# Two stacked recurrences on one core: the first network placed in fewer halves of a round, the second layer 16 steps behind the first in place of 18

**Profile.** How to read it: one execution, slowest core, us unless ns; L and a number is a source line. 1 busy time by engine, 2 the same in 40 slices (tenths; PEclk the granted TensorE clock), 3 DMA queues, 4 the chain that set the end, 5 groups by cost and what they waited for, 6 DMA issues and landing times.

```text
span 360.6 us, 15203 instructions
## 1 busy us (share of the span) xinstructions
PE 303.3 (84%) x5743; PEld 258.5 (72%) x5743; DVE 272.8 (76%) x1576; ACT 201.0 (56%) x859; POOL 144.3 (40%) x608
## 2 busy tenths in 40 slices
PE   5456889999899999999999999998999999765541
PEld 4344678878797878787888888787978887654431
DVE  3468677788888888878888888888888888776353
ACT  3423344466666666665666565666665665644343
POOL 2142325353535354444445354535353444422220
DMA  3300000000000000000000000000000000000000
GB/s 87 88 13 4 9 3 9 4 9 5 12 9 2 16 6 16 5 16 2 19 4 17 2 18 4 17 4 9 10 5 17 9 5 9 4 10 0 10 3 15
DMA packets 7858, 4.55 MB, mean 13 GB/s; under 512 B 2639, under 2 KB 7272, under 8 KB 7784
## 3 DMA queue, kind: packets, MB, share of 16 engines
q1 hardware_dynamic: 7624, 3.31, 3.4%
q10 hardware_dynamic: 160, 0.27, 0.2%
HBM read 2.52 MB, written 1.05 MB: 10 GB/s over the span
## 4 chain that ended last, share of the span: by engine, by line
DVE 38%; PE 31%; ACT 16%; issue 6%; POOL 6%; SPq 2%; DMA 1%; ACTq 0%; DVEq 0%; POOLq 0%
PE pre L497 19%; DVE mixed L929 9%; DVE gates L936 6%; ACT cell_tanh L705 5%; PE pre L473 5%; ACT gates L701 5%; DVE h_high L942 4%; DVE inner L1031 3%; ACT relus L713 2%; PE ps_a L512 2%; ACT pre L696 2%; POOL rstd L418 2%; DVE gate_v L977 2%; DVE seg L973 1%; DVE seg L969 1%
## 5 line engine op out<-in xcount | busy, mean ns | idle before, releaser
L497 PEld LDWEIGHTS pre<-h_high,whb 128*128 128x128 bf16 x3048 | 117.4, 108 | 60.0 <-DVE h_high L942 47.9
L497 PE MATMUL pre<-h_high,whb 128*128 128x16 f16 x3048 | 127.3, 177 | 28.6 <-DVE h_high L942 26.3
L390 POOL TENSOR_TENSOR h_now<-mixed,cell_tanh 128x16 f32<-128x16 f32 x256 | 57.0, 223 | 157.6 <-ACT cell_tanh L705 157.1
L497 PE MATMUL pre<-h_low,whb 128*128 128x16 f16 x2032 | 95.0, 176 | 8.3 <-POOL h_low L393 8.2
L705 ACT ACTIVATE cell_tanh<-gates 128x16 f32<-128x16 f32 x256 | 55.0, 215 | 80.1 <-DVE gates L936 73.8
L473 PE MATMUL pre<-x_t,wx 128*128 128x128 f32 x256 | 95.6, 485 | 1.0 <-ACT wx L671 0.6
L929 DVE SCALAR_TENSOR_TENSOR mixed<-gates 128x48 f32<-128x48 f32 x256 | 57.1, 223 | 47.9 <-ACT gates L701 43.4
L701 ACT ACTIVATE gates<-pre 128x64 f32<-128x64 f32 x256 | 55.6, 217 | 61.3 <-PE pre L497 56.0
L497 PEld LDWEIGHTS pre<-h_low,whb 128*128 128x128 bf16 x2032 | 75.2, 105 | 14.5 <-POOL h_low L393 9.7
L393 POOL TENSOR_TENSOR h_low<-h_now,h_high 128x16 f16<-128x16 f32 x256 | 57.6, 225 | 36.9 <-POOL h_now L390 0.4
L473 PEld LDWEIGHTS pre<-x_t,wx 128*128 128x128 f32 x256 | 63.7, 313 | 1.4 <-issue 0.7
(11 more groups left out here) (162 smaller groups left out, 305.8 us busy)
## 6 DMA issues: line engine op xcount, KB each, us to landing
x_tok<-in_x SPq DMA_DIRECT2D x16, 64.0 KB
out_x<-o_tok SPq DMA_DIRECT2D x16, 64.0 KB
wh<-in_L_cond_Wh SPq DMA_DIRECT2D x2, 256.0 KB, 3.2
wx<-in_L_cond_Wx ACTq DMA_DIRECT2D x1, 256.0 KB, 3.6
wx<-in_L_cond_Wx SPq DMA_DIRECT2D x1, 256.0 KB, 4.1
beta<-in_L_ffn_norm_beta SPq DMA_DIRECT2D x1, 64.0 KB, 3.1
gamma<-in_L_ffn_norm_gamma SPq DMA_DIRECT2D x1, 64.0 KB, 3.7
win<-in_L_ffn_Win SPq DMA_DIRECT2D x2, 32.0 KB
```

Of the source, the lines that this page charges most:

```text
L390: nc.gpsimd.tensor_tensor(h_now[l][:, :], mixed[l][:, 0], cell_tanh[l][:, :], ALU.mult).then_inc(h_ready[l], 1)
L497: mm = pe.matmul(pre[l][p][:, q, s], whb[l][:, wp, g * D:(g + 1) * D], h_part_of(l, was, part, before), start=False, stop=True, skip_group ...
```

**Timings so far.**

| what | value |
|---|---|
| time, median of 3 | 359.2 us (358.9 to 359.51) |
| profiled execution | 362.4 us, span 360.6 us |
| TensorE (PE) busy | 303.3 us, 84% |
| VectorE (DVE) busy | 272.8 us, 76% |
| ScalarE (ACT) busy | 201.0 us, 56% |
| GpSimd (POOL) busy | 144.3 us, 40% |
| chain that ended last | DVE 38%, PE 31%, ACT 16%, issue 6%, POOL 6% |
| granted TensorE clock, mean | 1.00 of full speed |

**Reference program.**

```python
# x: (16, 128, 128); both layers
preact = x_t @ Wx + b + prev_h @ Wh          # 4 gates of 128
i, f, o, g = split(preact); next_c = sigmoid(f) * prev_c + sigmoid(i) * tanh(g)
next_h = sigmoid(o) * tanh(next_c)

# layer 0's network: a cluster, then a tile of 8 in it, by largest calibrated gate
cluster_idx = argmax(calibrate(h @ cluster_sigs.T))
tile_idx = cluster_idx * 8 + argmax(calibrate(h @ sigs.T)[cluster_idx])
comp = tanh(gelu(h @ compress_w1 + compress_b1) @ compress_w2 + compress_b2)
mag = relu(comp @ spline_w1[tile_idx] + b1[tile_idx]) @ spline_w2[tile_idx] + b2[tile_idx]
x1 = x + layernorm(h + mag * directions[tile_idx] * output_scale) * gamma + beta

# layer 1's network, h being layer 1's recurrence over x1
s = h @ Win + bin
out = x1 + (sum_over_16(relu(s * W1 + b1) * W2) + b2) @ Wout + bout
```

**Change tried.** The second layer starts at step 0 of round r+2 in place of step 2. Layer 0's routing lies in halves 1 to 5 (it was 1 to 7), its spline in 8 to 11 (it was 9 to 12); the products, turns and copies that belong to them move with them. The four input products of layer 1 lie in halves 13, 14, 15 and 16 in place of 15, 17, 18 and 19; the second network's sums and its output keep their places.

```diff
-LAG1 = 2
+LAG1 = 0
...
-ROUTE_AT = [(1, 1), (1, 2), (1, 3), (2, 0), (2, 1), (2, 2), (2, 3), (3, 0), (3, 1), (3, 2), (3, 3), (4, 0), (4, 1),
-            (4, 2), (5, 0), (5, 1), (5, 1), (5, 2), (6, 0), (6, 1), (6, 1), (6, 2), (7, 0), (7, 1), (7, 1)]
-SPLINE_AT = [(9, 1), (9, 2), (9, 3), (10, 0), (10, 1), (10, 2), (11, 1), (12, 0), (12, 1)]
-AGGREGATE_AT = 11
+ROUTE_AT = [(1, 1), (1, 2), (1, 3), (2, 0), (2, 1), (2, 1), (2, 2), (2, 3), (3, 0), (3, 1), (3, 1), (3, 2), (3, 3),
+            (4, 0), (4, 1), (4, 1), (4, 2), (4, 3), (5, 0), (5, 1), (5, 1), (5, 2), (5, 3), (6, 0), (6, 1)]
+SPLINE_AT = [(8, 0), (8, 1), (8, 2), (8, 3), (9, 0), (9, 1), (10, 1), (10, 2), (11, 1)]
+AGGREGATE_AT = 10
...
-L1_X_AT = [15, 17, 18, 19]
-TURN_H_AT = [6, 7]
+L1_X_AT = [13, 14, 15, 16]
+TURN_H_AT = [5, 6]
 FFN1_END_AT, TURN_X_AT, FFN1_IN_AT = 4, 5, [6, 7]
-TURN_TILE_AT, GATHER_AT, TURN_X1_AT = 8, 9, 14
+TURN_TILE_AT, GATHER_AT, TURN_X1_AT = 6, 7, 12
...
-H_TOK_AT, TILE_T_AT, SPLINE_ROW_AT, X1_T_AT = (8, 0), (8, 0), (9, 0), (14, 0)
+H_TOK_AT, TILE_T_AT, SPLINE_ROW_AT, X1_T_AT = (6, 0), (6, 1), (7, 1), (12, 0)
...
-TILE_AT, RSTD_AT, KEEP_AT, X_BETA_AT = (7, 0), (11, 0), (8, 1), (10, 1)
+TILE_AT, RSTD_AT, KEEP_AT, X_BETA_AT = (6, 0), (10, 1), (8, 1), (11, 1)
```

**After the run.** The edit cost 10.7% of the run time.

The changed kernel takes 397.76 us (397.72 to 397.77, 4 runs) against 359.28 us: 38.5 us more, ratio 1.107 (95% interval 1.105 to 1.109). The profiled execution took 397.77 us with a span of 396.0 us.

What follows compares the result with a forecast made beforehand. No one engine was taken to set the whole round: TensorE and VectorE bound different stretches. From 359.2 us, -4.1, +0.6 and +2.0 at the ends and +10.5 for the rounds gave 368.2 us, range 356.5 to 377.

Steps and rivals of the forecast that it cites:

- The ends: First and last rounds, outside the fourteen full ones: step count falls from 146 to 144, -1.5 us alone.
- Two single steps fewer: At the end, two steps of the second layer alone, 2.06 us each, go: -4.1 us.
- two double steps more: At the start, two early steps become double ones, 0.3 us more each: +0.6 us.
- an uncovered end: After the last recurrence step, the last chunk's three sums, product with wout and output add now follow: +2.0 us.
- The rounds: The fourteen full rounds decide: +0.75 us a round, +10.5 us in all.
- Routing: Halves 1 to 3: five operations a half instead of four keep VectorE busy, so the halves shorten by only a part.
- Input products: Three second-layer products, 0.63 us each, go from halves 1 to 3 to 13, 14 and 0: about +1.9 us.
- the turn of x1: It leaves half 14, taking 0.3 us off the cost of the moved input products.
- Tile choice: TensorE meets it three quarters of a half sooner after VectorE makes it, so it waits there; no separate size.
- Light halves 8 to 10: Halves 8 and 9, now light, were to return part of TensorE's wait at the tile choice; no separate size.
- the earlier variance: With the light halves, it was to return part of TensorE's wait at the tile choice; no separate size.
- The rival: Freed halves shorten as much as halves 13 to 0 lengthen, only the ends count: about 357.7 us; faster given 0.22.

**Why the prediction was right in direction and wrong in size.**

The forecast was 368.2 us, slower, with a range up to 377; the kernel takes 397.76 us. The main cause, shown by undoing parts: packing layer 0's network into fewer halves costs about 24.6 us by itself. With that alone, products and lag as before, the kernel took 385.54 us against 360.97. About half of it is the denser routing on VectorE, which took 12.1 us when it was changed alone. Moving the input products of the second layer to halves 13 to 16 adds 13.75 us on top (399.29 against 385.54 us), and the shorter lag gives 1.5 us back.

**The ends: right.** Two single steps fewer, two double steps more and an uncovered end were forecast as -1.5 us. The changed kernel lies 1.5 us below the one that differs from it in the lag alone (397.76 against 399.29 us, two occasions). One kernel can differ by up to 2.2 us between occasions (359.28 and 361.45 us for the kernel before), but the traces of these two bear it out: from the first to the last chunk's routing both take 320.9 us, and what lies behind is 45.2 us in the changed kernel against 46.8. Behind the last recurrence step, chunk 15's network used to start after 0.4 us, which the output add took. Now three sums and a product stand there too, and it starts 2.56 us after the last h (384.46 to 387.02 us): 2.2 us more, where 2.0 were forecast.

**The rounds: the term that failed.** It was put at +0.75 us a round, and measured +2.35 between the two traces. The forecast took a round of before as 18.94 us; from half 1 to half 1 it is 19.15 us on average, which makes no difference to the sum. It priced the input products at 1.9 less 0.3 us, so it counted on 0.85 us of net return from the halves before them, without a number for any part of it. These halves lost 1.5 us instead, since one loss had the wrong sign and another had no number:

- *Routing.* The forecast said that the halves freed of input products "can shorten by only a part". They got longer: halves 1 to 5 went from 5.92 to 6.64 us. With the routing's places alone changed, products left where they were, they took 6.66 us and the kernel 12.1 us more than before. Five operations moved into these halves from halves 6 and 7, which stayed at 2.08 us against 2.06. So each costs about 0.14 us where it went (0.72 / 5) and nothing comes back where it left. Adding the three products to those halves or taking them out changed nothing there (6.71 and 6.72 us). The chain of waits of the kernel before already ran mostly through VectorE there, beside a TensorE that was busy for 3.82 of 3.82 us:

```profile
219.98 0.22 DVE seg L969
220.20 0.14 DVE mixed L929
220.34 0.07 DVE seg L971
220.41 0.15 DVE gates L936
220.56 0.26 DVE inner L1031
```

- *Input products.* Forecast: 1.9 us a round in halves 13 to 0, and 0.3 off for the turn of x1. Moving the products alone cost 0.95 us a round (4.46 to 5.41) and 13.75 us in all. Between the kernel before and the changed one, where the turn leaves too, TensorE's own time over these halves went from 4.58 to 5.73 us, 1.15 in place of 1.6. The mechanism holds, and the size was too large. Of the added products one stands next to another input product and takes 0.50 us more, one 0.63, one 0.55: 1.68 us, not 1.9. And TensorE's full busy time still had slack: before, the four sets of 20 recurrent products took 0.52 to 0.67 us of the chain in these halves, in the changed kernel 0.52 to 0.53. The share of the weight load rose from 89 to 92% (4.07 of 4.58, 5.29 of 5.73 us), while the busy share of the products was 100% in both. The Trainium skill, "Perfetto Trace Analysis", section "Identifying the Most-Contended Engine", says that the busy share of matmuls is no good measure of how near TensorE is to its peak, and names the weight loads' share as one to use instead; the traces agree with these numbers.
- *Tile choice.* Named in the forecast but not given a number. TensorE asks for the chosen tile in half 6, right behind the last routing operation of half 5. It stands 0.95 us in front of work that is ready: 0.4 us until VectorE has the result, 0.08 until GpSimd starts on the one-hot row and 0.47 from there until TensorE starts. Halves 6 and 7 take 3.18 us against 2.06.
- *What was to return it.* Light halves 8 to 10 returned 0.31 us. By VectorE's starts the earlier variance returned nothing: halves 11 and 12 take 2.76 us in both kernels. But the wait itself did go. Before, TensorE stood for the low part of h, which GpSimd made behind the variance's root, 8.2 us in all, and after 0.2. By the ends of TensorE's recurrent products these two halves take 2.51 us against 3.02. What hides this from VectorE is a new wait beside TensorE:

```profile
215.26 0.28 ACT L754 ACTIVATE x_t<-ps_b 128x128 f32<-128x128 f32 x1 [0.63 <-PE ps_b L637]
...
216.06 0.17 DVE L942 TENSOR_TENSOR h_high<-mixed,cell_tanh 128x16 f16<-128x16 f32 x1 [0.95 <-ACT cell_tanh L705]
```

This is the timeline of the changed kernel in half 12. The copy of the turned x1 now comes a half after x1 is made, and not a half later still. ScalarE waits 0.63 us for it, with a rectifier of the second network and the cell's tanh behind, and VectorE then waits 0.95 us with h. Before, no idle time stood ahead of this copy; in the changed kernel it is 10.6 us over 16 chunks. The chain of waits does not run through it: TensorE works there without a gap.

```profile
235.87 0.63 PE pre L473 x2
236.50 0.23 PE ps_b L637
236.72 0.52 PE pre L497 x20
```

No run took the earlier turn alone back, so its price is not shown. Stages measured on another engine move by up to 0.5 us each in this way; the round and the difference that the moved products make (0.95 us) come out the same on both.

**How the parts add.** In time: routing 12.1 us, the rest of the packing about 12.0 (385.54 against 373.55, two occasions), products 13.75, lag -1.5: 36.3 us of the 38.5 measured. This sum runs from 361.45 to 397.76 us by its making, and the 2.2 us that are missing are the kernel before on its two occasions (359.28 against 361.45). So the single parts are sure to about 2 us where two occasions meet. The products were moved only with the packed network, as x1 is not ready for them earlier.

**The wait is not the price.** With the tile choice one half later in the changed kernel, the wait of TensorE fell from 17.0 to 1.2 us, but the time only by 6.3 us, from 397.76 to 391.44. One of the spline's operations then stood ahead of the cell state in half 9, and halves 8 to 10 took 0.61 us more. What the early tile choice costs can't be had apart from the slots that it needs. So the 12.0 us of "the rest of the packing" are not divided by cause. By place they lie in halves 6 and 7: against the kernel with the routing alone changed, 1.12 us a round more there, and 0.29 and 0.10 less in halves 8 to 10 and 13 to 16.

**The rival.** That the freed halves shorten by as much as the others lengthen had been put at 357.7 us. None of the kernels with the denser routing had halves 1 to 5 under 6.6 us.

**What to carry to other kernels.**

In a software pipeline whose engines follow one common order, price each stage by the engine that limits it there: an operation moved from a stage that another engine limits into a stage that its own engine limits is a pure loss, 0.14 us apiece here, times every round. Which engine that is, the chain of waits told here, and the busy shares did not. Fill the time in which an engine waits for another anyway: leaving one of two operations out of the 0.45 us between cell state and h cost 6.5 us. Filler that is free beside the busy engine (three products of 0.63 us) costs as soon as it is moved to where its own engine is full (0.95 us a round). Saving two fill steps once, 1.5 us here, pays only if each of the 15 rounds loses less than 0.1 us.

**What the runs showed of the hardware.**

On operations of 128x64 and 128x48 in float32, VectorE starts an independent instruction 0.12 to 0.14 us after the start of the one before, while that one's recorded time is 0.20 to 0.23 us; one that depends on the operation just before it starts 0.26 to 0.29 us after. An independent operation put between two dependent ones is free: their starts stay 0.26 us apart. The Trainium skill, "Perfetto Trace Analysis", section "Optimizing Scalar/DVE Operations", says that a profiled latency is about twice the time for which the engine is taken, as the acknowledgement of the write overlaps with the next instruction; the starts above agree for independent neighbours, with somewhat less than a factor of two.

The way from VectorE over ScalarE's tanh (0.22 us) back to VectorE takes 0.45 us from start to start. The order of a list is worth time at an equal count: of two kernels with 23 routing operations in halves 1 to 5, the one that keeps two of them in that time is 6.5 us faster than the one that keeps one (373.55 against 380.09 us).
